# Another sequence of the calls in each engine's step of a state-space and feed-forward block

### Which function is being tuned?

```python
proj = input_states @ in_proj_w.T            # gate | x, B, C | dt
xBC = silu(conv_over_4_tokens(xBC) + conv_b)
scores = einsum('bcihn,bcjhn->bcijh', Cc, Bc) * Ldec * dtc
y_intra = einsum('bcijh,bcjhp->bcihp', scores, xc)
states = einsum('bcjh,bcjhn,bcjhp->bchpn', dtc * dlast, Bc, xc)
y_inter = einsum('bcihn,bchpn->bcihp', Cc * exp(cum)[..., None], prev)
y = (y_intra + y_inter).reshape(b, l, H, P) + Dp[None, None, :, None] * x
g = y * silu(gate)
g = gg * rsqrt(mean(gg * gg) + EPS) * norm_w   # by group of 1024 channels
return g @ out_w.T
```

### What does the change do?

In the `step` of TensorE, ScalarE, VectorE and GpSimd the same calls stand in another sequence, in even and odd steps. `x_times_D` on GpSimd has one wait more. Nothing else is changed. A call whose block lies outside the computation, or has no transposes (the C blocks), returns without an instruction; `silu_bc` acts only on B and C blocks, which come in odd steps.

```diff
--- before.py
+++ after.py
@@ -581,51 +581,51 @@
                 g, m = divmod(T, MT)
                 s = slot0(T)
                 if m == 0:
+                    g_transposes(T - 1, 0)
+                    project(s)
+                    x_transposes(s - LAG)
+                    gate(T, 0)
+                    inter(T, 0)
+                    g_transposes(T - 1, 1)
+                    project(s + 1)
+                    scores(T + 1)
+                    x_transposes(s + 1 - LAG)
+                    intra(T, 0)
+                    prefix_state(g, 1)
+                    project(s + 2)
+                    gate(T, 1)
+                    x_transposes(s + 2 - LAG)
+                    inter(T, 1)
+                    project(s + 3)
+                    out_product(T - 1)
+                    tile_state(g, 0)
+                    x_transposes(s + 3 - LAG)
+                    intra(T, 1)
+                    project(s + 4)
+                    x_transposes(s + 4 - LAG)
+                    tile_state(g, 1)
+                else:
                     project(s)
                     x_transposes(s - LAG)
                     g_transposes(T - 1, 0)
+                    inter(T, 0)
                     gate(T, 0)
-                    inter(T, 0)
+                    intra(T, 0)
+                    scores(T + 1)
                     project(s + 1)
+                    x_transposes(s + 1 - LAG)
+                    project(s + 2)
+                    x_transposes(s + 2 - LAG)
+                    inter(T, 1)
                     g_transposes(T - 1, 1)
-                    scores(T + 1)
-                    project(s + 2)
-                    intra(T, 0)
-                    prefix_state(g, 1)
-                    x_transposes(s + 1 - LAG)
-                    x_transposes(s + 2 - LAG)
                     gate(T, 1)
-                    inter(T, 1)
                     x_transposes(s + 3 - LAG)
                     project(s + 3)
-                    tile_state(g, 0)
                     project(s + 4)
+                    prefix_state(g + 1, 0)
+                    intra(T, 1)
                     x_transposes(s + 4 - LAG)
                     out_product(T - 1)
-                    tile_state(g, 1)
-                    intra(T, 1)
-                else:
-                    project(s)
-                    g_transposes(T - 1, 0)
-                    x_transposes(s - LAG)
-                    inter(T, 0)
-                    gate(T, 0)
-                    project(s + 1)
-                    scores(T + 1)
-                    inter(T, 1)
-                    x_transposes(s + 1 - LAG)
-                    g_transposes(T - 1, 1)
-                    intra(T, 0)
-                    project(s + 2)
-                    x_transposes(s + 2 - LAG)
-                    prefix_state(g + 1, 0)
-                    gate(T, 1)
-                    project(s + 3)
-                    project(s + 4)
-                    x_transposes(s + 3 - LAG)
-                    intra(T, 1)
-                    out_product(T - 1)
-                    x_transposes(s + 4 - LAG)
 
             pe.wait_ge(const_ready, 6)
             pe.wait_ge(xn_done, PT + MT)
@@ -835,78 +835,78 @@
                             split_hi(q[i])
 
                 if m == 0:
+                    tap0(s)
+                    gT_head(T - 1, 0)
+                    x_evac(s - LAG)
+                    relus(T + 1, 0)
                     heads_of(0)
-                    x_evac(s - LAG)
-                    gT_head(T - 1, 0)
-                    tap0(s)
+                    gT_head(T - 1, 1)
+                    s_head(T, 1)
+                    gate_silu(T, 0)
+                    silu_bc(s)
                     heads_of(1)
-                    relus(T + 1, 0)
                     heads_of(2)
-                    gate_silu(T, 0)
+                    tap0(s + 1)
                     heads_of(3)
-                    silu_bc(s)
+                    decays(T + 1, 0)
+                    x_head(T, 1)
+                    tap0(s + 2)
+                    x_head(T + 1, 0)
                     silu_bc(s + 1)
                     silu_bc(s + 2)
-                    gT_head(T - 1, 1)
+                    relus(T + 1, 1)
+                    decays(T + 1, 1)
+                    heads_of(4)
                     squares(T - 1, 1)
-                    tap0(s + 1)
-                    decays(T + 1, 0)
                     x_evac(s + 1 - LAG)
-                    x_head(T, 1)
-                    tap0(s + 2)
+                    tap0(s + 3)
                     x_evac(s + 2 - LAG)
-                    heads_of(4)
-                    s_head(T, 1)
+                    squares(T, 0)
+                    gate_silu(T, 1)
                     x_evac(s + 3 - LAG)
                     heads_of(5)
-                    x_head(T + 1, 0)
                     silu_bc(s + 3)
                     silu_bc(s + 4)
-                    gate_silu(T, 1)
-                    tap0(s + 3)
-                    relus(T + 1, 1)
-                    squares(T, 0)
+                    s_head(T + 1, 0)
                     heads_of(6)
+                    tap0(s + 4)
                     x_evac(s + 4 - LAG)
-                    tap0(s + 4)
-                    decays(T + 1, 1)
-                    s_head(T + 1, 0)
                 else:
                     heads_of(0)
+                    silu_bc(s)
+                    tap0(s)
                     relus(T + 1, 0)
+                    silu_bc(s + 1)
+                    squares(T - 1, 1)
                     x_evac(s - LAG)
-                    tap0(s)
+                    heads_of(1)
+                    gate_silu(T, 0)
                     gT_head(T - 1, 0)
-                    s_head(T, 1)
-                    relus(T + 1, 1)
-                    gate_silu(T, 0)
+                    heads_of(2)
                     x_head(T, 1)
                     tap0(s + 1)
-                    heads_of(1)
                     x_evac(s + 1 - LAG)
-                    heads_of(2)
-                    silu_bc(s)
-                    silu_bc(s + 1)
+                    s_head(T, 1)
+                    tap0(s + 2)
                     heads_of(3)
+                    x_evac(s + 2 - LAG)
+                    x_head(T + 1, 0)
+                    gT_head(T - 1, 1)
+                    relus(T + 1, 1)
+                    tap0(s + 3)
+                    gate_silu(T, 1)
+                    x_evac(s + 3 - LAG)
+                    silu_bc(s + 2)
                     heads_of(4)
-                    x_evac(s + 2 - LAG)
-                    tap0(s + 2)
-                    gT_head(T - 1, 1)
-                    squares(T - 1, 1)
                     decays(T + 1, 0)
-                    x_head(T + 1, 0)
                     decays(T + 1, 1)
+                    squares(T, 0)
                     heads_of(5)
-                    tap0(s + 3)
-                    x_evac(s + 3 - LAG)
+                    heads_of(6)
                     tap0(s + 4)
-                    silu_bc(s + 2)
-                    gate_silu(T, 1)
+                    silu_bc(s + 3)
                     s_head(T + 1, 0)
                     x_evac(s + 4 - LAG)
-                    silu_bc(s + 3)
-                    heads_of(6)
-                    squares(T, 0)
                     silu_bc(s + 4)
 
 
@@ -1149,74 +1149,74 @@
                         split_lo(dve, V, q[i])
 
                 if m == 0:
+                    weigh(T, 1)
+                    gT_rest(T - 1, 0)
                     tap(s, 1)
-                    gT_rest(T - 1, 0)
+                    rest_of(0)
+                    y_inter(T, 0)
                     tap(s, 2)
                     tap(s, 3)
+                    rest_of(1)
+                    scores_out(T + 1)
+                    tap(s + 1, 1)
+                    tap(s + 1, 2)
+                    prefix_state(g, 1)
+                    weigh(T + 1, 0)
+                    tap(s + 1, 3)
+                    gT_rest(T - 1, 1)
+                    rest_of(2)
+                    y_all(T, 0)
+                    y_inter(T, 1)
+                    tap(s + 2, 1)
+                    rest_of(3)
+                    tap(s + 2, 2)
+                    tap(s + 2, 3)
+                    tap(s + 3, 1)
+                    tap(s + 3, 2)
+                    tile_state(g, 0)
+                    rest_of(4)
+                    rest_of(5)
+                    y_all(T, 1)
+                    tap(s + 3, 3)
+                    tap(s + 4, 1)
+                    tap(s + 4, 2)
+                    tile_state(g, 1)
+                    tap(s + 4, 3)
+                    outcome(T - 1)
+                    rest_of(6)
+                else:
+                    tap(s, 1)
+                    y_inter(T, 0)
                     weigh(T, 1)
-                    y_inter(T, 0)
+                    tap(s, 2)
+                    tap(s, 3)
+                    scores_out(T + 1)
                     rest_of(0)
```

(85 more changed lines are left out.)

### What did one profiled run look like?

The page is one execution under the profiler, slowest core; times in us unless marked ns, Lnnn a source line. Parts: engine busy times, 40 slices in busy tenths (PEclk is TensorE's granted clock), DMA queues, the critical chain, the costliest instruction groups (busy, mean ns, idle before and its releaser), DMA issues.

```text
span 635.4 us, 9516 instructions; the slowest of 8 cores (628.3 to 635.4 us)
## 1 busy us (share of the span) xinstructions
PE 551.4 (87%) x3188; PEld 287.2 (45%) x3188; DVE 541.7 (85%) x711; ACT 500.8 (79%) x874; POOL 415.3 (65%) x319
## 2 busy tenths in 40 slices
PE   0567927899999999999999999999999999798585
PEld 0233513444545554455455545555455545344232
DVE  3548996999899989999999989998999899757845
ACT  2537628999799979997999799979998989698212
POOL 1000032998598849894979397939793989689710
PEclk9968976999999999999999999999999999899779
DMA  7933255443444353435333534362345343720000
GB/s 212 296 107 98 110 188 213 147 153 107 160 144 147 108 167 135 140 105 186 119 121 129 195 99 145 124 197 90 123 155 190 85 158 100 215 68 1 1 1 33
DMA packets 24959, 83.71 MB, mean 132 GB/s; under 512 B 3280, under 2 KB 3920, under 8 KB 24784
## 3 DMA queue, kind: packets, MB, share of 16 engines
q1 hardware_dynamic: 24064, 82.25, 39.9%
q10 hardware_dynamic: 848, 0.86, 0.5%
HBM read 82.44 MB, written 0.66 MB: 131 GB/s over the span
## 4 chain that ended last, share of the span: by engine, by line
DVE 40%; PE 33%; issue 9%; ACT 9%; POOL 5%; DMA 4%; SPq 0%; ACTq 0%; DVEq 0%; POOLq 0%
DVE z L1007 11%; PE bank L470 9%; PE bank L472 9%; PE bank L471 8%; DVE wo_lo L366 7%; DVE wg_lo L366 5%; DVE wx_lo L366 4%; DVE dec L1059 3%; PE bank L498 2%; PE bank L540 2%; DMA nw<-in_nw 2%; DVE gT_lo L1024 2%; ACT dec L800 2%; DMA wo_hi<-in_wmod 2%; PE bank L556 2%
## 5 line engine op out<-in xcount | busy, mean ns | idle before, releaser
L1007 DVE SCALAR_TENSOR_TENSOR z<-bank,conv_c,z 128x511 f32<-128x511 f32 (+3 forms) x240 | 170.1, 716 | 24.6 <-ACT z L728 21.6
L470 PE MATMUL bank<-hT_hi,wx_hi 128*128 128x512 f16 (+1 forms) x320 | 121.7, 380 | 12.6 <-DVE wx_lo L366 11.4
L472 PE MATMUL bank<-hT_hi,wx_lo 128*128 128x512 f16 (+1 forms) x320 | 121.6, 380 | 0.0
L471 PE MATMUL bank<-hT_lo,wx_hi 128*128 128x512 f16 (+1 forms) x320 | 121.4, 379 | 0.0
L1436 POOL TENSOR_TENSOR g_sb<-g_sb,sg 128x512 f32<-128x512 f32 x32 | 42.1, 1314 | 70.3 <-DVE g_sb L1051 70.3
L1404 POOL TENSOR_TENSOR xall<-xall,pw 128x512 f32<-128x512 f32 x32 | 39.3, 1249 | 71.3 <-DMA cdec<-cdec_dram 69.8
L366 DVE SCALAR_TENSOR_TENSOR wo_lo<-raw,nw,wo_hi 128x512 f16<-128x512 f32 x64 | 85.3, 1381 | 0.3 <-ACT wo_hi L709 0.3
L1429 POOL TENSOR_TENSOR s_lo<-dec,s_hi 128x1024 f16<-128x1024 f32 x32 | 70.2, 2194 | 13.2 <-ACT s_hi L817 13.2
L728 ACT ACTIVATE z<-bank,conv_c 128x512 f32<-128x512 f32 x80 | 60.1, 751 | 22.9 <-PE bank L472 21.8
L800 ACT ACTIVATE dec<-dec,cols 128x128 f32<-128x128 f32 x256 | 77.9, 393 | 0.0
L1416 POOL TENSOR_TENSOR g_sb<-g_sb,yin 128x512 f32<-128x512 f32 x32 | 57.3, 1791 | 0.1
(11 more groups left out here) (172 smaller groups left out, 1329.0 us busy)
## 6 DMA issues: line engine op xcount, KB each, us to landing
raw<-in_w SPq DMA_DIRECT2D x104, 512.0 KB, 4.7
dec<-cum_dram SPq DMA_DIRECT2D x32, 512.0 KB, 6.1
wo_hi<-in_wmod SPq DMA_DIRECT2D x6, 512.0 KB, 11.3
wo_lo<-in_wmod SPq DMA_DIRECT2D x6, 512.0 KB, 12.1
xall<-in_x SPq DMA_DIRECT2D x4, 256.0 KB, 8.0
wg_hi<-in_wb SPq DMA_DIRECT2D x1, 1024.0 KB, 9.1
z<-gate_dram SPq DMA_DIRECT2D x2, 256.0 KB, 4.2
dec<-in_x SPq DMA_DIRECT2D x2, 256.0 KB, 4.5
```

The source lines that it names most:

```text
L470: mm(out_ap, ah, bh, start=(k == 0), stop=False)
L471: mm(out_ap, ah, bl, start=False, stop=False)
L472: last = mm(out_ap, al, bh, start=False, stop=(k == n_k - 1))
L1007: V.scalar_tensor_tensor(z[:, n % 3, s:w], proj[pos % NPB][:, 0:w - s], conv_w(g, j, 3 - s), z[:, n % 3, s:w], op0=ALU.mult, op1=ALU.add). ...
```

### What were the times without the change?

| what | before |
|---|---|
| median of 3 runs | 641.03 us (637.33 to 654.95) |
| profiled execution, own time | 637.47 us |
| span of its slowest core | 635.4 us (cores 628.3 to 635.4) |
| PE (TensorE) busy | 551.4 us, 87% |
| DVE (VectorE) busy | 541.7 us, 85% |
| ACT (ScalarE) busy | 500.8 us, 79% |
| POOL (GpSimd) busy | 415.3 us, 65% |
| DMA | 83.71 MB, mean 132 GB/s |
| chain that ended last | DVE 40%, PE 33%, issue 9%, ACT 9%, POOL 5%, DMA 4% |

### What happened to the run time?

Change in run time: -2.9%.

The changed kernel takes 619.3 us (median of 4 runs, 618.06 to 620.87) against 639.18 us before: a ratio of 0.9709, interval 0.9664 to 0.9754. The profiled execution took 619.08 us, with a span of 617.4 us on its slowest core and 611.7 to 617.4 us on the eight.

The account below looks back on a forecast made before the run. The prediction took TensorE as the bound, VectorE close behind. It summed 641 - 5 + 2 = 638 us, or 634 against the undisturbed time near 637, and said 636 us, range 626 to 652.

Parts of the forecast that it names:

- TensorE bounds the kernel before, with VectorE close behind: Over 310 to 390 us: TensorE, busy 78.04 of 80 us, was taken as the bound, VectorE at 76.38 close behind.
- At best 1.6 us a group can be saved: Steady groups: 64.37 us less TensorE's busy 62.8 leaves about 1.6 us a group, some 11 us over seven groups.
- 5 us saved less 2 us lost: Whole kernel: about 5 us expected saved and 2 us lost through the new order.
- The small waits are what a new order changes, above all the transposes behind the masked scores: Odd steps: projections between scores and next transposes should free much of 7.8 us; other waits 15.6 and 18.6 us.
- GpSimd's idle time is slack: GpSimd before the gate product: its 65.1 us of waiting is slack, since it is busy only 65.41 of 80 us.
- Seven like groups, and nothing for the last one: Savings counted over seven groups, 120 to 545 us; last group, GpSimd busiest (40.62 of 45 us), same work, counted nothing.
- The start was given nothing: Start of the kernel: the prediction's sum has no term for it.
- The late second state update costs 0.5 us a group: Even steps: the second state update, late and close before the next inter product, may cost some 0.5 us a group.
- The added wait costs nothing: GpSimd's product with D: its extra wait for the squares of tile T-2 should find its count already reached.
- The strongest way to slower: Even steps: VectorE's late third tap delays a projection 2 us a group, 16 us in eight groups, 655 us; slower 0.21.

### Why was the prediction wrong?

The kernel went from 639.18 to 619.3 us, outside the range of 626 to 652, and faster by 2.9% where 0.13 had been given to over 2%. The main cause: **before, VectorE set the pace of the steps, because GpSimd's work ran beside its SBUF instructions and stretched them; the new sequence lets them overlap less, and TensorE, whose own work is 1.3 us a group shorter, sets the pace.** The number that shows it: with the old sequence untouched on all engines, and four GpSimd products cut to an eighth of their columns, a group fell from 64.36 to 62.95 us with TensorE busy throughout; the same cut in the changed kernel left its 63.07 us as they were. What was shown is that the overlap cost the old sequence the whole difference in the steady groups (6.4 of the 16.2 us gained, as means of the cores). How each single move lowered it was not isolated. Nor does a run show that the shorter instructions alone made TensorE gapless in the new sequence, in which VectorE waits 5.4 us a group: with GpSimd's old list put back VectorE was busy only 56.4 us a group, and the group took 65.5 us.

Step by step:

- *TensorE bounds the kernel before, with VectorE close behind.* Wrong. TensorE's 78.04 of 80 us busy was read as the bound. With 3.5 us of matmuls a group left out the old kernel's group did not shorten (64.8 us after 64.36). The profile page had it: the chain that ended last was 40% VectorE and 33% TensorE, and VectorE's 60.8 us of busy time with its waits of 3.3 us for a tap and for the products of the scores nearly fill the 64.4 us.
- *At best 1.6 us a group can be saved.* The cap held: 1.3 us a group was saved, 6.4 us over five groups. It was a cap from TensorE's busy time, and TensorE is now gapless. The forecast of 5 us saved less 2 us lost was only low here.
- *The small waits are what a new order changes, above all the transposes behind the masked scores.* This wait did vanish (7.8 us before, none after), and with 0.9 us a group it was nearly all of TensorE's idle time. But it vanished with the old sequence too once GpSimd had less to do, and with only TensorE's and ScalarE's new lists it grew to 1.45 to 1.83 us, so the projections put between were not the lever. VectorE's wait for ScalarE's tap grew from 15.6 to 17.6 us, and ScalarE now waits 25.5 us for projections. What shrank was the length of VectorE's instructions: 60.8 to 57.3 us a group. The split of the output weights gave 3.4 us (eight a group, 1.32 to 0.89 us) and the product with the scores 1.2 us, and the split of the input weights took 1.0 us back (five a group, 1.31 to 1.51 us).
- *GpSimd's idle time is slack.* True of its waits, and it hid that GpSimd's busy time has a price on VectorE: on an undisturbed VectorE the split takes 0.74 us, beside GpSimd's products mostly 1.52 and up to 1.76 us. The Trainium skill (SBUF — State Buffer, Who interferes with whom) says that a VectorE instruction with two SBUF inputs contends with a GpSimd instruction that reads SBUF, and that one with at most one SBUF input, outside the 2-port performance modes, does not. The trace agrees: the split (two SBUF inputs) went from 1316 to 889 ns, the taps (one PSUM, one SBUF input) stayed at 714 and 716 ns.
- *Seven like groups, and nothing for the last one.* This is the term of the sum that failed most. The end gave 7.8 us: 5.4 between the ends of the output products of tiles 10 and 12, and 2.4 from there to that of tile 14. Projections run out there and TensorE comes early. In the kernel before, the output product of tile 12 waited 3.3 us for the late VectorE; on six of eight cores it then ran partly at the lower clock level, 7.0 to 7.9 us instead of 5.3. In the changed kernel it waited 1.0 us and ran in 5.3 us on all eight. Moving the one call it waited for changed nothing (638.28 us, the wait then fell on a weight split, 2.8 us), but less GpSimd work brought the stretch to 60.0 us. So this points to the same cause, VectorE's lateness. In the next stretch the output product of tile 14 runs in 5.3 us at full clock instead of 6.7 to 8.2 us. There GpSimd's own work is on the chain in both kernels, and the four shortened GpSimd products brought the stretch from 46.2 us to 40.7 to 42.6 us in the old sequence and from 43.8 to 38.6 us in the new one, so not all of it is overlap. The last two output products lie 1.5 us further apart than before, which is not explained.
- *The start was given nothing* and gave 3.5 us. Of that 1.6 us lie ahead of TensorE's first product for the scores, at some 90 us, where the cores of one run differ by 5 to 6 us; that part is not explained. The 1.9 us behind it lie in the first steps.
- *The late second state update costs 0.5 us a group.* It didn't: VectorE waited 1.2 us in four groups for the products of the state update, and TensorE not at all in these groups. The call had been the last but one of TensorE's even step before, so it hardly moved.
- *The added wait costs nothing.* On no core of the changed kernel is GpSimd idle for over 0.15 us before the product with D. It was not run by itself.
- *The strongest way to slower*, VectorE's third tap late and 655 us, did not happen in the whole set. It did where the sequences don't match: with TensorE's and ScalarE's new lists alone TensorE waited 4.7 us a group for taps and the kernel took 694.3 us. With VectorE's and GpSimd's alone it took 707.96 us, with VectorE's old list in the changed kernel 665.74 us, and with GpSimd's old list 644.91 us.

The fewer table loads (four instead of six a group, 1.28 us each) explain 2.6 us of ScalarE's shorter busy time, but not the gain: the old sequence with six loads ran a group in 62.95 us once GpSimd had less to do.

### What carries over to other kernels?

When two engines are both over 90% busy, ask of each whether its instructions last as long as they do alone; where the same instruction takes now 0.74 and now 1.5 us, its engine's busy time is no fixed cost and may be the real bound. Read the bound from the chain of waits, and test it by taking work away with the order kept, on the suspected engine and on the one that disturbs it. Call sequences of several engines are one design: half of a good set was 9 to 11% slower than the old set, so neither judge nor tune one engine's list alone.

### What did the runs show of the hardware that was not expected?

- Less work can be slower: the changed kernel without 16 matmuls a group took 65.25 us a group instead of 63.07, and VectorE's splits then met GpSimd (split of the gate weights 1690 to 2270 ns, four splits of the output weights in a row 3.91 to 5.77 us).
- The stretch is mutual: GpSimd's product of the state took 1.04 us alone and 2.02 us beside VectorE's weight splits, and its sum with the inter product 1.27 us and up to 2.25 us.
- A wait of TensorE can be paid twice. After an idle of 3.3 us ahead of the output product of tile 12 its granted clock fell to the lower level (1.2 GHz) for 3.4 us and more on six of the eight cores, and the product took 7.0 to 7.9 us instead of 5.3; on the other two cores the clock stayed at 1.00 after the same wait. Ahead of the last output product 1.4 us of idle were followed by a mean clock of 0.64 to 0.79 on all eight cores of the changed kernel; with VectorE's and GpSimd's new lists alone, where TensorE stood still for 7.1 us once in each group, it was 0.95 over the steady groups.
